# The first layer's feed-forward with tokens in columns, and its gate transfers ahead of the next attention's stacks

### Which function is being tuned?

```python
def _sq_relu(h):
    return jnp.square(jax.nn.relu(h))
out_shared = _sq_relu(xf @ Ws1) @ Ws2                        # Ws1 128x64, Ws2 64x128
logits = xf @ Wr                                             # xf 800x128, Wr 128x8
top_vals, top_idx = jax.lax.top_k(logits, TOP_K)
rw = jax.nn.softmax(top_vals.astype(jnp.float32), axis=-1)
onehot = jax.nn.one_hot(top_idx, N_EXPERTS, dtype=x.dtype)
prob = jnp.trunc(jnp.einsum('tk,tke->te', rw, onehot))
h = _sq_relu(jnp.einsum('td,edf->tef', xf, W1))              # W1 8x128x64
y = jnp.einsum('tef,efd->ted', h, W2)                        # W2 8x64x128
out_routed = jnp.einsum('ted,te->td', y, prob)
...
x = x + jnp.tanh(g_ffn[0]) * (out_shared + out_routed)       # of the normalised x
x = x + jnp.tanh(g_xattn[1]) * _L1_xattn_ref(_layernorm(x, axis=-1), ctx_1024, ctx_1024, ...)
```

### What was edited?

`ffn` is taken out. `ffn_columns` learns a unit without a gate matrix (ReLU, then its square as a product with itself), a last unit of 64 rows, and the opening of the next attention. In its SyncE stream, the store of the gates and their eight loads stand ahead of `opening.open_stacks`, which loads the next context, stores the key parts and loads the stacks, the mask and the group matrix. The two banks that the old form cleared at its start are no longer cleared.

```diff
-def ffn(nc, K, kind, XT, units, width, rows, down, gates=None, side="left", opening=None):
...
-def ffn_columns(nc, K, kind, XT, gates, wa, wg, down, n_units, per, side="left"):
+def ffn_columns(nc, K, kind, XT, gates, wa, wg, down, n_units, per, side="left", last=P, opening=None):
...
+    act_fn, rows = ACT.Silu if wg else ACT.Relu, [P] * (n_units - 1) + [last]
...
-        a_ps, g_ps, o_ps, t_ps = s.banks("a", 2), s.banks("g", 2), s.banks("o", 2), s.banks("t", 2)
+        a_ps, o_ps, t_ps = s.banks("a", 2), s.banks("o", 2), s.banks("t", 2)
+        g_ps = s.banks("g", 2) if wg else None
...
                     for x in range(2):
                         src = g_dram[(2 * u + x) // per].rearrange("(a t) -> a t", a=1).broadcast_to([64, B * T])
                         sp.dma_start(G[u % NS_][64 * x:64 * x + 64, :], src).then_inc(loaded[u % NS_], 16)
+                if opening:
+                    opening.open_stacks(sp)
+
+            if opening:
+                @block.gpsimd
+                def _(pool):
+                    opening.open_pool(pool)
...
-                        nc.tensor.matmul(a_ps[i % 2][:, 0:cols], wa(u), XT[:, x * cols:(x + 1) * cols], start=True, stop=True)
-                        if i >= 2:
-                            pe.wait_ge(h_ready, i - 1)
-                        nc.tensor.matmul(g_ps[i % 2][:, 0:cols], wg(u), XT[:, x * cols:(x + 1) * cols], start=True,
-                                         stop=True).then_inc(up_full, 1)
+                        i_ = nc.tensor.matmul(a_ps[i % 2][0:rows[u], 0:cols], wa(u), XT[:, x * cols:(x + 1) * cols],
+                                              start=True, stop=True)
+                        if wg:
+                            if i >= 2:
+                                pe.wait_ge(h_ready, i - 1)
+                            i_ = nc.tensor.matmul(g_ps[i % 2][0:rows[u], 0:cols], wg(u), XT[:, x * cols:(x + 1) * cols],
+                                                  start=True, stop=True)
+                        i_.then_inc(up_full, 1)
...
+                if opening:
+                    opening.open_split(dve, range(8, 12))
                 for i in range(steps):
...
-                    hi = h[i % NHID][:]
-                    v.tensor_tensor(hi, sg[i % 2][:], g_ps[i % 2][:, 0:cols], ALU.mult).then_inc(h_ready, 1)
+                    r = rows[u]
+                    hi, a = h[i % NHID][0:r, :], sg[i % 2][0:r, :]
+                    v.tensor_tensor(hi, a, g_ps[i % 2][0:r, 0:cols] if wg else a, ALU.mult).then_inc(h_ready, 1)
...
-            ffn(nc, K, 0, XT, [(up[:, 0:512], None, 0, 512, (0, 8)), (up[:, 512:576], None, 512, 64, None)], 576,
-                [P] * 4 + [64], down, gates, "right", heads)
+            ffn_columns(nc, K, 0, XT, gates, lambda u: up[:, u * P:min((u + 1) * P, 576)], None,
+                        lambda u: down[0:64 if u == 4 else P, u, :], 5, 1, "right", 64, heads)
```

More of the change, by code:

```diff
@@ L2218, in _ @@
                             pe.wait_ge(h_ready, i - 1)
-                        nc.tensor.matmul(o_ps[x][:, 0:cols], down(u), h[(i - 2) % NHID][:], start=(u == 0),
+                        nc.tensor.matmul(o_ps[x][:, 0:cols], down(u), h[(i - 2) % NHID][0:rows[u], :], start=(u == 0),
                                          stop=(u == n_units - 1)).then_inc(down_done, 1)
@@ L2236, in _ @@
                         act.wait_ge(h_ready, i - 1)
-                    nc.scalar.activation(sg[i % 2][:], a_ps[i % 2][:, 0:cols], ACT.Silu).then_inc(act_ready, 1)
+                    r = rows[i // 2]
+                    nc.scalar.activation(sg[i % 2][0:r, :], a_ps[i % 2][0:r, 0:cols], act_fn).then_inc(act_ready, 1)
                 for x in range(2):
```

### What did one profiled run look like?

One profiled execution on the slowest core, in us unless ns is written; L12 is line 12 of the kernel. 1 busy time (PEld: TensorE's weight loads), 2 busy tenths in 40 slices (PEclk: granted clock), 3 DMA queues, 4 the chain that ended last, 5 costly groups with the idle time before them and its releaser, 6 DMA issues. The chain is left out here.

```text
span 2153.3 us, 40336 instructions
## 1 busy us (share of the span) xinstructions
PE 1872.8 (87%) x15083; PEld 1322.8 (61%) x15083; DVE 1565.5 (73%) x2974; ACT 1214.8 (56%) x2030; POOL 970.8 (45%) x961
## 2 busy tenths in 40 slices
PE   3389999999999996699999999899999999594748
PEld 3246665666656664377777777777788887352534
DVE  3377877778787774578798899989888887553335
ACT  0166666666666662277677777667677776221212
POOL 1147766667666763067666666843333330000000
PEclk7599999999999998889899999999999999796969
DMA  1300000010000001485235454444444441214523
GB/s 51 82 16 28 14 14 15 14 29 14 15 15 15 1 1 50 113 112 128 78 93 128 113 128 117 100 102 107 101 123 108 120 115 39 64 62 126 143 66 90
DMA packets 88662, 153.29 MB, mean 71 GB/s; under 512 B 26616, under 2 KB 65616, under 8 KB 83740
## 3 DMA queue, kind: packets, MB, share of 16 engines
q1 hardware_dynamic: 84150, 131.79, 25.3%
q10 hardware_dynamic: 4326, 19.02, 3.2%
HBM read 122.89 MB, written 27.88 MB: 70 GB/s over the span
## 5 line engine op out<-in xcount | busy, mean ns | idle before, releaser
L1048 DVE CUSTOM_DVE_ANT_0 attn_prob<-attn_score,heads_bias 100x1444 f32<-100x1444 f32 x256 | 424.1, 1657 | 103.4 <-PE attn_score L843 101.1
L971 ACT ACTIVATE attn_prob<-attn_prob,attn_nmax 100x1444 f32<-100x1444 f32 x256 | 383.8, 1499 | 146.9 <-DVE attn_nmax L1048 140.1
L1366 POOL TENSOR_TENSOR attn_acc<-attn_acc,attn_z 121x400 f32<-121x400 f32 (+2 forms) x352 | 366.2, 1040 | 67.9 <-ACT attn_z L1529 19.9
L853 PEld LDWEIGHTS attn_ring<-k_ident,attn_prob 100*121 100x121 f32 (+1 forms) x3072 | 377.2, 192 | 27.3 <-issue 6.3
L853 PE MATMUL attn_ring<-k_ident,attn_prob 100*121 100x100 f32 (+1 forms) x3072 | 376.2, 274 | 0.1
L1522 ACT ACTIVATE attn_z<-attn_score,attn_bias 121x400 f32<-121x400 f32 (+2 forms) x416 | 246.6, 593 | 225.5 <-PE attn_score L1403 222.6
L1414 PE MATMUL attn_av<-attn_z,attn_V 121*128 121x400 f32 (+2 forms) x832 | 353.3, 510 | 0.0
L1403 PE MATMUL attn_score<-attn_Q,attn_kT 128*121 128x400 f32 (+2 forms) x832 | 350.4, 504 | 3.3 <-DVE attn_rm L1591 3.2
L1591 DVE SCALAR_TENSOR_TENSOR attn_rm<-attn_score,attn_bias,attn_rm 121x400 f32<-121x400 f32 (+2 forms) x384 | 242.2, 631 | 123.6 <-ACT attn_z L1522 120.0
L784 POOL TENSOR_TENSOR attn_pT<-attn_pT,heads_GT 121x400 f32<-121x400 f32 x216 | 221.2, 1042 | 148.7 <-ACT attn_pT L964 148.4
L964 ACT COPY attn_pT<-attn_ring 121x400 f32<-121x400 f32 x408 | 198.3, 490 | 97.4 <-PE attn_ring L853 85.1
(11 more groups left out here) (429 smaller groups left out, 2505.8 us busy)
## 6 DMA issues: line engine op xcount, KB each, us to landing
heads_stack<-keyparts SPq DMA_DIRECT2D x192, 270.8 KB
keyparts<-heads_kparts SPq DMA_DIRECT2D x16, 1083.0 KB, 5.4
ffn_G<-gates SPq DMA_DIRECT2D x56, 200.0 KB, 3.6
heads_keys<-ctxT ACTq DMA_DIRECT2D x14, 722.0 KB, 7.4
attn_kT<-ctxT SPq DMA_DIRECT2D x10, 722.0 KB, 8.8
attn_V<-in_ctx SPq DMA_DIRECT2D x10, 665.5 KB
ctxT<-attn_ctxT SPq DMA_DIRECT2D x8, 722.0 KB, 3.3
attn_ctx<-in_ctx SPq DMA_DIRECT2D x8, 665.5 KB
```

The costliest lines, as they stand in the source:

```text
L853: i_ = nc.tensor.transpose(ps[0:kc, x * T:(x + 1) * T], prob[:, s % NP, c0:c0 + kc], ident[0:T, 0:T])
L971: nc.scalar.activation(p, p, ACT.Exp, bias=nmax[:, n % 2, h_:h_ + 1], scale=-1.0, accum_out=den[:, n % 2, h_:h_ + 1]).then_inc(prob_ready, 1)
L1048: v.tensor_tensor_reduce(prob[:, s % NP, :], s_ps[0:T, 0:S2], bias[n % 2][:], 1.0, FLT_MAX, ALU.add, ALU.min, nmax[:, n % 2, h_:h_ + 1]).t ...
L1366: nc.gpsimd.tensor_tensor(a[0:kc, :], a[0:kc, :], zz[0:kc, c, :], ALU.add).then_inc(summed, 1)
```

### What were the times without the change?

| what | us |
|---|---|
| median of three runs | 2162.94 |
| profiled execution's own time | 2155.05 |
| its span in the trace | 2153.3 |
| TensorE busy | 1872.8 (87%) |
| VectorE busy | 1565.5 (73%) |
| ScalarE busy | 1214.8 (56%) |
| GpSimd busy | 970.8 (45%) |
| first layer's feed-forward | 856.2 to 898.9 |
| preparation of the queries | 899.3 to 914.4 |
| first score of the next attention | 917.46 |

### What happened to the run time?

New time over old: 0.9934, so faster.

The changed kernel took 2144.46 us (median of nine runs, 2136.34 to 2151.57) against 2158.45 us for the kernel before on the same chip (nine runs, 2154.06 to 2166.42). The ratio is 0.9934, 95% interval 0.9912 to 0.9956: about 14 us less, between 9.5 and 19.0 us. Measured again on another occasion, unchanged, it took 2135.04 us against 2154.52 us, ratio 0.9912, interval 0.9884 to 0.9939.

A forecast was written before the change was run, and what follows sets the result against it. The prediction let the first queries, behind the transfer stream, bound the gain: the feed-forward ends some 20 us earlier, but the first score moves only from 917.5 to about 906 us, 11.5 us gained, giving 2151 us, range 2139 to 2160.

The forecast's parts named there:

- Nothing else runs in the stretch, so it counts one for one: From first layer's feed-forward (856.2 us) to second layer's first attention score (917.5 us), savings shorten the program one for one.
- The feed-forward ends some 20 us earlier, at 21.8 us: First layer's feed-forward: ten steps of 400 columns replace eight sequential batches, the last addition moving from 898.6 to 878 us.
- VectorE's 1.15 us: VectorE time for one gated step, product and gating, read from the fourth layer and applied to the first layer's feed-forward.
- The stacks start at 18.3 us, the stream ends at 44.8 us, the first score comes at 49.8 us: Second attention's opening: stacks issued at about 874.5 us, stacks and masks done near 901, first score at about 906.
- The queries' load lands 3 us after its issue, and the first score follows: Second attention's first queries: stores done about 903 us, load landing near 906, first score at about 906.
- They wait because they stand behind the stream in one queue: First queries, ready at about 884 us, have three stores that go behind the stacks and masks, to about 903 us.
- Slower, if the gates' broadcasts were much slower than the other transfers: Gate loads run slow, stacks start near 888 us, queries land at 920, about 2166 us; slower by over 0.5%: chance 0.06.

### Why was the prediction right?

Times in this part, where nothing else is said, count from the start of the first layer's feed-forward. The stream is what SyncE's queue loads for the next attention: the stacks (parts of the keys, stored to DRAM and loaded back), a mask and a group matrix.

**The main cause.** The feed-forward of the first layer got 18.5 us shorter, from 42.9 to 24.4 us, and 8.0 us of it went again ahead of the next attention, because the stores of its first queries complete only when the stream is over: their load waited 11.0 us for them, before 3.4 us. The first score came at 50.9 and 51.0 us in two traces of the changed kernel, against 61.4 and 62.9 us in two of the kernel before: 10.4 to 12.0 us sooner. The prediction had 11.5 us and 2151 us, in a range of 2139 to 2160; measured were 2144.46 us against 2158.45 us, a ratio of 0.9934 (0.9912 to 0.9956). The 2151 us were counted from 2162.94 us, a median of three runs; from the median of nine the same gain gives about 2147 us. Faster by over 0.5%, to which the prediction gave 0.53, is what the middle of this interval says, but its upper end doesn't; the second comparison (0.9884 to 0.9939) lies wholly beyond 0.5%.

**Nothing else runs in the stretch, so it counts one for one.** Held, as far as the scatter lets it be seen. The start of the feed-forward scattered from 854.0 to 863.7 us of the program and the attention from 885.3 to 893.4 us, in kernels with either feed-forward. The 10.4 to 12.0 us lie within the first interval of the whole program (9.5 to 19.0 us); the second comparison (ratio 0.9912, so at least 13 us by its interval) is a little more than the stretch shows. In the second traces of the two kernels, whose spans differ by 15.0 us, 12.0 us lie in the stretch, 1.3 us in the attention and about 2 us behind it. Whether the change has a part in these last, or scatter alone, was not found.

**The feed-forward ends some 20 us earlier, at 21.8 us.** The kind was right, the size was 2.6 us off: it ended at 24.4 us. The gates came as foreseen (first gating at 7.3 us, forecast near 8). But the steps were costed by VectorE's 1.15 us. In the new form they are some 1.35 us apart, which is TensorE's one matmul up and one down of 400 columns, and each product waits 0.16 us for ScalarE, which waits for the matmul. The trace of the kernel before could have told: on the chain of the fourth layer's feed-forward each matmul of 400 columns, up, gate or down (two records in the trace), takes 0.67 us, and the steps come at the pace of three of them, 2.0 us, not at VectorE's:

```profile
2102.04 0.67 PE ffn_a L2208 x2
2102.71 0.67 PE ffn_g L2211 x2
2103.39 0.67 PE ffn_o L2219 x2
```

The new form has two of them a step. From about 869 to 875 us of the program, moreover, the granted clock was 0.50 (1.2 GHz); it fell while TensorE stood waiting 4.8 us for the first gated product. A row of the same matmul took 1.54 us there, and 0.83 us at 1.00 (2.4 GHz). This cost nothing at the end: the stream of transfers was later still.

**The stacks start at 18.3 us, the stream ends at 44.8 us, the first score comes at 49.8 us.** Measured: 18.4, about 45.6 and 50.9 us. This step carried the sum: without it the forecast would have been the full gain of the feed-forward. That the queries follow the stream was shown by making it shorter: with the second mask and group matrix loaded after the queries, the load of the queries was issued 3.8 us sooner and the first score came 3.1 us sooner.

**The queries' load lands 3 us after its issue, and the first score follows.** The load was not what the score waited for last; that the time fits is luck. Its data had arrived 2.4 us after its issue. But the block that prepares the queries ends only once the load is issued, and VectorE clears the banks of the attention only after that: from the issue to the first score it took 3.4 us, and the profile puts the score's wait down to the clearing. The prediction left this clearing out of its sum.

**They wait because they stand behind the stream in one queue.** The queue was not the reason. With the queries' stores and load issued by ScalarE on its own queue, the stores still took 15.4 us, the load was issued 48.7 us after the start, and the kernel took 2141.34 us, no better than the change. The stores are held by the other queue's transfers (with the transfer engines idle they took 3.5 us in the kernel before), and not only their completion is late: of their 0.23 MB 0.06 moved at once, and 0.16 only 8.8 us and more after the first store was issued, while the stream ran out. That a semaphore's increment waits for all earlier writes of the transfer engine, of whatever queue, is what the Trainium skill says in "DMA: Bandwidth & Descriptors", section "Queues, rings and completion order"; it does not account for late data, and how the other queue's transfers held these up is not shown.

**Both halves of the change are needed.** The new feed-forward with the transfers in their old order was slower than the kernel before, 2166.16 us, ratio 1.0054 (1.0036 to 1.0072): the gates' store of 25 KB took 21.4 us behind the stream, VectorE waited 35.6 us for gates, and the first score came at 77.7 us. The old feed-forward with transfers of the gates' size ahead of the stream stayed where it was, 2152.83 us, ratio 0.9986 (0.9968 to 1.0005): its queries came late enough to find the stream over.

**Slower, if the gates' broadcasts were much slower than the other transfers.** They were not: while the gates were loaded, slices of 1.75 us moved up to 245 GB/s, where the stacks move some 165.

### What carries over to other kernels?

When a stage is shortened, look up what was transferred under its cover: here a stream that ended nine microseconds ahead of the stores that come next (894.8 against 904.15 us in the kernel before) became the limit when the stores came 18 us earlier and the stream itself ended 7 us later. Small transfers that something waits for belong ahead of large ones in time; another queue did not let them past. Look, too, at what ends the last wait: here a block that stays open for one wait, and a clearing behind it. And a pace read from one engine in another stage holds only if that engine set the pace there.

### What did the runs show that was not expected?

- Three stores of 75 KB on ScalarE's queue, with nothing ahead of them there, took 15.4 us (median) to complete while SyncE's queue was streaming; on SyncE's idle queue the same stores took 3.5 us in the kernel before.
- A quarter of the packets of these stores moved within 3.6 us of the first issue, and the rest came late; the transfer engines' packets show this, the time to landing alone does not.
- 1.13 MB taken out of the stream brought the queries' load forward by 3.8 us, where a rate of some 165 GB/s would give 6.8.
- Unchanged code scattered nearly as much as the change is worth: the changed kernel reached the start of the stretch after 863.7 us in one trace and after 854.2 us in the next, and the attention took 885 to 887 us in six traces and 891.4 and 893.4 us in the two whose granted clock from 1000 to 1100 us was 0.83 (0.90 to 0.93 in the others).
